# Tokens interleaved over the four row groups of a scan kernel's outer product

**Profiler page.** How to read it: one execution, slowest core, us unless ns; L and a number is a source line. 1 busy time by engine, 2 the same in 40 slices (tenths; PEclk the granted TensorE clock), 3 DMA queues, 4 the chain that set the end, 5 groups by cost and what they waited for, 6 DMA issues and landing times.

```text
span 891.3 us, 16926 instructions; the slowest of 8 cores (888.4 to 891.3 us)
## 1 busy us (share of the span) xinstructions
PE 686.4 (77%) x6592; PEld 341.9 (38%) x6592; DVE 800.8 (90%) x887; ACT 750.4 (84%) x594; POOL 690.2 (77%) x561
## 2 busy tenths in 40 slices
PE   0366878878787878869787887878788787888886
PEld 0232433334343434434343443434343343334344
DVE  7638888999999989999998989999898999999995
ACT  0078999989899898989899898998989899999940
POOL 6338989898998989898998989899898988810101
PEclk9999999999999999999999999999999999999998
DMA  2231212122121121222112122211212121211000
GB/s 66 75 86 34 65 42 69 34 66 51 53 57 51 46 65 61 47 66 55 41 50 64 56 51 65 59 45 49 65 47 56 59 52 51 63 51 47 17 18 13
DMA packets 70609, 47.00 MB, mean 53 GB/s; under 512 B 54521, under 2 KB 60986, under 8 KB 70458
## 3 DMA queue, kind: packets, MB, share of 16 engines
q1 hardware_dynamic: 70530, 45.93, 18.9%
HBM read 34.18 MB, written 11.73 MB: 52 GB/s over the span
## 4 chain that ended last, share of the span: by engine, by line
POOL 64%; issue 10%; ACT 9%; DVE 8%; PE 3%; DMA 1%; SPq 1%; POOLq 0%; DVEq 0%; ACTq 0%
POOL delta_parts_sb L365 9%; POOL dx_parts_sb L365 7%; ACT state L733 6%; POOL rstd L1026 6%; DVE state L841 6%; POOL dx_tok L368 5%; POOL sp_t L368 5%; POOL x_ln L328 4%; POOL sp_e L358 4%; POOL sp_u L337 3%; POOL sp_c L353 3%; POOL b_tok L368 3%; POOL rstd L1028 3%; POOL sp_c L351 3%; ACT decay L745 2%
## 5 line engine op out<-in xcount | busy, mean ns | idle before, releaser
L841 DVE TENSOR_TENSOR_SCAN state<-decay,state 128x1040 f32<-128x1040 f32 x256 | 610.0, 2394 | 31.6 <-issue 20.6
L733 ACT ACTIVATE state<-input_ps 128x1024 f32<-128x1024 f32 x252 | 520.7, 2066 | 41.7 <-PE input_ps L556 41.7
L595 PE MATMUL y_ps<-state,c_cols 128*32 128x128 f32 x3968 | 274.7, 406 | 25.8 <-DVE y_tok L860 25.5
L745 ACT ACTIVATE decay<-exponent_ps 128x1024 f32<-128x1024 f32 x252 | 272.4, 1081 | 17.9 <-PE exponent_ps L543 17.9
L556 PE MATMUL input_ps<-dx_rows,b_rows 128*128 128x512 bf16 x504 | 164.0, 409 | 56.8 <-ACT state L733 56.8
L543 PE MATMUL exponent_ps<-delta_rows,a_rows 128*128 128x256 bf16 x1008 | 163.4, 288 | 35.0 <-ACT decay L745 30.7
L595 PEld LDWEIGHTS y_ps<-state,c_cols 128*32 128x32 f32 x3968 | 115.5, 120 | 116.6 <-issue 82.2
L543 PEld LDWEIGHTS exponent_ps<-delta_rows,a_rows 128*128 128x128 bf16 x1008 | 89.6, 103 | 110.3 <-ACT decay L745 81.8
L365 POOL CAST delta_parts_sb<-sp_t 128x256 bf16<-128x256 f32 x45 | 95.4, 2120 | 4.8 <-DVE sp_e L358 2.9
L1026 POOL TENSOR_SCALAR rstd<-moments 128x1 f32<-128x1 f32 x48 | 56.7, 1182 | 53.8 <-DVE moments L964 26.2
L556 PEld LDWEIGHTS input_ps<-dx_rows,b_rows 128*128 128x128 bf16 x504 | 29.7, 99 | 176.8 <-ACT state L733 161.7
(11 more groups left out here) (132 smaller groups left out, 681.6 us busy)
## 6 DMA issues: line engine op xcount, KB each, us to landing
b_rows<-b_parts SPq DMA_DIRECT2D x128, 72.0 KB
dx_rows<-dx_parts SPq DMA_DIRECT2D x128, 72.0 KB
delta_rows<-delta_parts SPq DMA_DIRECT2D x256, 36.0 KB
b_parts<-b_parts_sb SPq DMA_DIRECT2D x16, 192.0 KB, 2.7
dx_parts<-dx_parts_sb SPq DMA_DIRECT2D x16, 192.0 KB, 2.5
delta_parts<-delta_parts_sb SPq DMA_DIRECT2D x32, 96.0 KB, 2.7
x_in<-in_x SPq DMA_DIRECT2D x16, 128.0 KB, 2.2
x_res<-in_x SPq DMA_DIRECT2D x16, 128.0 KB, 2.3
```

Source lines behind the costliest of these rows:

```text
L595: last = mm(y_ps[32 * g:32 * g + 32, 0:P], c_cols[:, kp, t, :], state[:, kp, :, 1 + t], start=(s == 0 and n == 0), stop=(s == UNITS - 1 an ...
L733: act.activation(dst[:, 2 * s:2 * s + 2, :, :], filled[:, :].rearrange("p (q g d) -> p q g d", q=2, g=G), ACT.Copy).then_inc(input_placed. ...
L745: act.activation(decay[:, s % 4, :, 1:W], exponent_of(st, k, s)[:, :].rearrange("p (d t) -> p d t", t=TC), ACT.Exp).then_inc(decay_made.ha ...
L841: dve.tensor_tensor_scan(stretch, decay[:, s % 4, :, :].rearrange("p d t -> p (d t)"), stretch, 0.0, ALU.mult, ALU.add).then_inc(scanned.h ...
```

**Starting point.**

- median of 3: 893.16 us (893.14 to 893.83)
- span of the profiled execution, slowest core: 891.3 us
- VectorE busy: 800.8 us (90%)
- ScalarE busy: 750.4 us (84%)
- GpSimd busy: 690.2 us (77%)
- TensorE busy: 686.4 us (77%)
- chain of work that ended last: GpSimd 64%, issue 10%, ScalarE 9%, VectorE 8%
- DMA engines: 18.9% of the span

**Reference program.**

```python
x = layernorm(input)                       # (32, 512, 256)
xn = layernorm(x) * ln_w + ln_b
proj = xn @ w_xproj                        # 64 for dt, 64 for B, 64 for C
delta = softplus(proj[..., :64] @ w_dt + b_dt)
A = -exp(A_log)                            # (256, 64)
# for each token t, with a state h of 256 channels x 64:
h = exp(delta[t, :, None] * A) * h + (delta[t] * xn[t])[:, None] * B[t][None, :]
y[t] = h @ C[t]
x = input + (y + x * Dp) @ w_out
out = x + ffn(layernorm(x))                # 64 small two-layer nets
```

**Change tried.** The tokens of a tile are dealt out to the four row groups in turn (token 4q + g to group g) instead of in runs of 16 per chunk and group. The 8 tokens of one placement then lie side by side in the state buffer, and the placement writes 8 neighbouring words of each channel in turn and reads PSUM with a stride of 128 words, where it read PSUM in order and wrote words 65 apart. The write of the parts of B and of delta*x to DRAM becomes four DMAs, one for each group, with every fourth partition as its source. The views of the state in the sums for y, of the result y and of C follow.

```diff
-        b_written = sig("b_written", 16)
+        b_written = sig("b_written", 64)
-        dx_written = sig("dx_written", 16)
+        dx_written = sig("dx_written", 64)
+        def token_group(dram, g):
+            return dram[:, g * 2 * QT * P:(g + 1) * 2 * QT * P].rearrange("r (q c) -> q r c", c=P)
...
                 for g in range(G):
-                    lo = (k * TC + g * QT) * P
+                    lo = (2 * g + k) * QT * P
                     sp.dma_start(b_rows[32 * g:32 * g + TERMS, k, :, :].rearrange("p q c -> p (q c)"),
                                  every_part_thrice(b_dram[st.r + 1, :, lo:lo + QT * P])
...
             def write_b(st):
                 sp.wait_ge(*st.of(b_split, 2))
-                sp.dma_start(b_dram[st.r + 2].rearrange("r (p c) -> p r c", c=P),
-                             b_parts[:, :, :, :].rearrange("p a h c -> p (a h) c")).then_inc(b_written.handle, 16)
+                for g in range(G):
+                    sp.dma_start(token_group(b_dram[st.r + 2], g),
+                                 b_parts[g:P:G, :, :, :].rearrange("p a h c -> p (a h) c")
+                                 ).then_inc(b_written.handle, 16)
...
-                        last = mm(y_ps[32 * g:32 * g + 32, 0:P], c_cols[:, kp, t, :], state[:, kp, :, 1 + t],
+                        last = mm(y_ps[32 * g:32 * g + 32, 0:P], c_cols[:, kp, t, :], state[:, kp, :, 1 + G * (2 * s + n) + g],
...
-                dst = state[:, (k + 1) % 2, :, 1:W].rearrange("p d (g q) -> p q g d", g=G)
-                act.activation(dst[:, 2 * s:2 * s + 2, :, :],
-                               filled[:, :].rearrange("p (q g d) -> p q g d", q=2, g=G),
+                act.activation(state[:, (k + 1) % 2, :, 1 + 2 * G * s:1 + 2 * G * (s + 1)],
+                               filled[:, :].rearrange("p (t d) -> p d t", t=2 * G),
                                ACT.Copy).then_inc(input_placed.handle, 1)
...
-                dve.tensor_tensor(z_t[:, :, k * TC:(k + 1) * TC], tr_ps[:, 0:P].rearrange("p (t h) -> p h t", h=H2),
-                                  xd_t[:, (st.r - 1) % RING, :, k * TC:(k + 1) * TC],
+                tokens = slice(k * TC, (k + 1) * TC)
+                dve.tensor_tensor(z_t[:, :, tokens].rearrange("p h (q g) -> p h q g", g=G),
+                                  tr_ps[:, 0:P].rearrange("p (g q h) -> p h q g", g=G, h=H2),
+                                  xd_t[:, (st.r - 1) % RING, :, tokens].rearrange("p h (q g) -> p h q g", g=G),
                                   ALU.add).then_inc(z_made.handle, 1)
...
                     dve.tensor_copy(dst[:, :, h:h + 34 * (QT - 1) + 1:34],
                                     c_t[rows, st.r % C_RING, k * TC:(k + 1) * TC]
-                                    .rearrange("p (g q) -> p g q", g=G)).then_inc(c_placed.handle, 1)
+                                    .rearrange("p (q g) -> p g q", g=G)).then_inc(c_placed.handle, 1)
```

More of the change, by code:

```diff
@@ L465, in write_dx @@
                 sp.wait_ge(*st.of(dx_split, 2))
-                sp.dma_start(dx_dram[st.r + 2].rearrange("r (p c) -> p r c", c=P),
-                             dx_parts[:, :, :, :].rearrange("p h a c -> p (h a) c")).then_inc(dx_written.handle, 16)
+                for g in range(G):
+                    sp.dma_start(token_group(dx_dram[st.r + 2], g),
+                                 dx_parts[g:P:G, :, :, :].rearrange("p h a c -> p (h a) c")
+                                 ).then_inc(dx_written.handle, 16)
             def load_x(tile):
@@ L569, in last_y_sum @@
                         t = QT * g + q
-                        last = mm(input_ps[32 * g:32 * g + 32, ch], c_cols[:, 1, t, :], state[:, 1, ch, 1 + t],
+                        last = mm(input_ps[32 * g:32 * g + 32, ch], c_cols[:, 1, t, :], state[:, 1, ch, 1 + G * q + g],
                                   start=(q == 0), stop=(q == QT - 1))
```

**After the run.** The edit hardly moved the run time (+0.23%).

| | before | after |
|---|---|---|
| median of 11 runs | 893.18 us (892.75 to 894.33) | 895.36 us (893.90 to 897.22) |
| ratio | | 1.0023, 95% interval 1.0013 to 1.0032 |
| span of the profiled execution | 891.3 us | 894.9 us |
| VectorE busy | 800.8 us | 802.8 us |
| ScalarE busy | 750.4 us | 549.3 us |

A forecast was written before the change was run, and what follows sets the result against it. VectorE was taken to set the pace, with ScalarE and GpSimd right behind. Between 8 us (GpSimd's slack) and 25 us of gain, 14 us was taken as likeliest, giving 879 us, range 864 to 893 us.

The forecast's parts named there:

- some 210 us of work leave ScalarE: ScalarE's placements: from 2066 ns to about 1.2 us each, some 250 x 0.85 us in all, nearly all off the path.
- VectorE's 20.6 us of waiting ahead of the tiles' first scans: 18 waits on VectorE, about one a tile, for a chunk's last placement; a placement 0.85 us shorter removes them.
- VectorE alone would give 20 to 30 us: Gain from VectorE's idle time ahead of the scans, 31.6 us in all, before GpSimd takes part back.
- its 0.56 us of slack: GpSimd's carried-column copy ends at 462.64, its scan starts at 463.20; gaining only this, 15 tiles give 8 us.
- The added DMAs and the strided reads: Three more DMAs each for B and delta*x per tile, strided reads of y and C: small, mostly off the path.
- The way to a slower kernel: ScalarE's PSUM read at stride 128 costs 0.2 us more in 252 placements: about 920 us; chance of slower 0.12.

**Why the prediction was wrong.**

The forecast was 879 us, 8 to 25 us gained; measured were 895.36 us, 2.2 us lost.

- *The placement (ScalarE's copy of the outer product into the state buffer) falls to about 1.2 us and some 210 us of work leave ScalarE.* Right: 1103 ns in place of 2066, 243 us in 252 placements. Writing runs of 8 neighbouring words, each 32 bytes, and reading PSUM with a stride of 128 words takes ScalarE about half as long as writing words 65 apart and reading in order. What the strided read costs by itself was not measured; the placement is 80 ns above the exp of as many elements, read in order (1023 ns). The Trainium skill, page "SBUF — State Buffer", section "Door 1: The DMA port swizzle", says that SBUF accesses that go to a new line of 16 bytes each time pay for it; the halved placement (1103 in place of 2066 ns) agrees.
- *The shorter placement removes VectorE's 20.6 us of waiting ahead of the tiles' first scans, so VectorE alone would give 20 to 30 us.* Half right. That group of waits shrank to 1.7 us, but VectorE's idle time ahead of all scans fell only from 31.6 to 20.9 us: a tile's first scan now waits for GpSimd's copy of the carried column (0.49 us in one tile that was followed) or still for the placement (4.6 us in all).
- *GpSimd takes part of it back, but its chain of instructions is taken at the length it had, so each tile gains at least its 0.56 us of slack, 8 us in all.* This step failed. GpSimd's chain grew (its busy time went from 690.2 to 733.5 us). Its instructions that begin while a scan runs end only after the scan, so the short ones make progress between the scans, and VectorE's wait of 1.1 us at a tile's start was such a stretch: the second step of GpSimd's rstd (the reciprocal standard deviation of a layer norm) took 0.57 us there and takes 2.41 us without it, and its normalisation of x1 went from 3010 to 4871 ns in the mean of 14. VectorE's wait for GpSimd's rstd grew from 9.3 to 31.4 us, by 22.1 us, more than the 10.7 us that came free ahead of the scans and the 8.1 us of waiting for TensorE that went away, taken together. GpSimd's slack before was not free time that could be added to; it was made by VectorE's wait. It was also read at a scan in the middle of a tile, and not at the tile's first scan, whose wait was to go.
- *The added DMAs and the strided reads are small and mostly off the path.* Too small by 6 us, which turned a small gain into a small loss: the placement alone, without them, took 889.22 us. The changed kernel with the old reads took 890.70 us, 4.7 us less, and with the single DMAs 893.11 us, 2.2 us less. With the strided reads another normalisation of GpSimd (x_hat) starts 0.13 in place of 0.16 us ahead of the next scan and is held behind it (3287 ns in the mean; 1515 ns with the old reads).
- *The way to a slower kernel was to be a slow strided read of PSUM.* It was not: the placement with that read takes 1103 ns in place of 2066, and the loss came from GpSimd.

The main cause of the outcome: GpSimd's instructions are held behind VectorE's scans, and the change took away the idle stretch of VectorE in which they ran, so VectorE waits 22.1 us more for GpSimd. It is shown by two changes. With the last of eight placements of a chunk made slow again, so that VectorE's wait came back, the changed kernel took 886.20 us, 9 us less than with all eight fast. And with the normalisation of x1 moved from GpSimd to VectorE, the changed kernel took 873.84 us and the kernel before 892.43 us: with GpSimd relieved of this one instruction the faster placement is worth 18.6 us, close to the 20 to 30 us that the forecast put on VectorE alone.

**What to carry to other kernels.**

Where GpSimd runs beside long two-input instructions of VectorE, the idle time of VectorE may be what GpSimd lives on: before counting a wait of VectorE as gain, find the instructions of GpSimd that run in it, and price them as held (one scan, about 2 us, each). A small slack of an engine is to be trusted only if its instructions keep their length when the neighbour closes up; one and the same instruction at 0.57 and 2.41 us says that they do not. The cure is to take work off the engine that is held, even onto the busiest one: here an instruction of 0.48 us on VectorE, moved there from GpSimd in 14 tiles, made the changed kernel 21.5 us faster.

**What the runs showed of the hardware that was not expected.**

- An instruction of GpSimd on 128 x 1 elements that begins while a scan runs lasts until after that scan: 0.57 us between scans, 2.41 us beside one. On 128 x 256 elements the normalisation took 1.24, 3.3 or 5.45 us, held by no scan, one, or two in a row.
- To start first is not enough: x_hat 0.16 us ahead of a scan was not held, took 1.24 us, and that scan 2.56 us; 0.13 us ahead it was held and took 3.34 us, and the scan 2.33 us.
- A slower instruction made a kernel faster: 886.20 against 895.36 us with one of eight placements slowed by 0.9 us.
